# Mask of the local scores by ScalarE, value products by turns, weights and a batch's projections earlier, one activation table set

**Profiler page.** How to read it: one execution, slowest core, us unless ns; L and a number is a source line. 1 busy time by engine, 2 the same in 40 slices (tenths; PEclk the granted TensorE clock), 3 DMA queues, 4 the chain that set the end, 5 groups by cost and what they waited for, 6 DMA issues and landing times.

```text
span 1965.2 us, 48899 instructions
## 1 busy us (share of the span) xinstructions
PE 1820.4 (93%) x20152; PEld 1032.1 (53%) x20152; DVE 1702.2 (87%) x1743; ACT 1548.5 (79%) x2588; POOL 1242.8 (63%) x915
## 2 busy tenths in 40 slices
PE   5899978589999999999999999999999999999986
PEld 1233323345656656565666555655665656555653
DVE  4888963799989999989999899998999989999964
ACT  0355655688988899889988898888988988899852
POOL 2111101677778777877787678777877778778731
PEclk7799988889999999999999999999999999999999
DMA  3111220000000000100000000000000010000000
GB/s 87 47 60 51 79 72 30 1 2 2 5 31 26 2 2 13 31 12 18 2 13 7 28 26 2 13 7 28 26 2 13 4 31 2 2 2 13 2 2 22
DMA packets 27140, 40.23 MB, mean 20 GB/s; under 512 B 4480, under 2 KB 19072, under 8 KB 26928
## 3 DMA queue, kind: packets, MB, share of 16 engines
q1 hardware_dynamic: 26928, 37.20, 6.1%
HBM read 32.80 MB, written 4.39 MB: 19 GB/s over the span
## 4 chain that ended last, share of the span: by engine, by line
PE 68%; ACT 13%; DVE 9%; DMA 4%; issue 4%; POOL 2%; SPq 1%; DVEq 0%; POOLq 0%; ACTq 0%
PE ps_o L1069 14%; PE ps_g L1014 12%; PE ps_g L1057 8%; PE ps_s L1045 5%; PE ps_g L1023 5%; PE ps_f L1103 4%; PE ps_g L1099 3%; PE ps_f L1109 3%; ACT qk L1207 3%; PE ps_o L361 3%; PE ps_s L344 2%; PE ps_g L339 2%; ACT Pl L1236 2%; PE ps_s L1039 2%; ACT qT L1229 2%
## 5 line engine op out<-in xcount | busy, mean ns | idle before, releaser
L1014 PE MATMUL ps_g<-wqk,xs 128*128 128x512 f32 x768 | 418.8, 630 | 46.3 <-ACT xs L1191 24.4
L900 POOL TENSOR_TENSOR rsin<-qk,scaled_tab 128x1024 f32<-128x1024 f32 x192 | 452.1, 2378 | 0.0
L1069 PE MATMUL ps_o<-zT,M 128*128 128x256 f32 x1536 | 349.3, 380 | 0.0
L1069 PEld LDWEIGHTS ps_o<-zT,M 128*128 128x128 f32 x1536 | 289.5, 190 | 71.7 <-issue 34.2
L1023 PEld LDWEIGHTS ps_g<-ident,rot 128*128 128x128 f32 x1536 | 195.0, 144 | 212.6 <-issue 156.8
L911 POOL TENSOR_TENSOR step<-guess 128x32 f32<-128x32 f32 x96 | 106.9, 1114 | 282.3 <-ACT guess L1216 282.3
L1207 ACT COPY qk<-ps_g 128x512 f32<-128x512 f32 x384 | 228.2, 595 | 72.2 <-PE ps_g L1014 61.4
L1241 ACT COPY zT<-ps_g 128x512 f32<-128x512 f32 x384 | 197.1, 600 | 68.8 <-PE ps_g L1057 67.6
L1023 PE MATMUL ps_g<-ident,rot 128*128 128x128 f32 x1536 | 235.9, 278 | 2.9 <-ACT xnT L1254 2.9
L1370 DVE TENSOR_TENSOR rcos<-qk,scaled_tab 128x2048 f32<-128x2048 f32 x96 | 223.7, 2330 | 10.2 <-DVE rot L1384 0.5
L1384 DVE TENSOR_TENSOR rot<-rcos,rn 128x2048 f32<-128x2048 f32 x96 | 230.5, 2401 | 0.0
(11 more groups left out here) (142 smaller groups left out, 3070.2 us busy)
## 6 DMA issues: line engine op xcount, KB each, us to landing
wqk<-in_wqk SPq DMA_DIRECT2D x24, 256.0 KB, 4.5
Q<-q_parts SPq DMA_DIRECT2D x48, 96.0 KB
K<-k_parts SPq DMA_DIRECT2D x48, 96.0 KB
wvT<-in_wvT SPq DMA_DIRECT2D x6, 512.0 KB, 3.3
wo<-in_wo SPq DMA_DIRECT2D x6, 512.0 KB, 4.3
scaled_tab<-in_tab SPq DMA_DIRECT2D x24, 128.0 KB, 2.1
w<-in_w SPq DMA_DIRECT2D x6, 341.0 KB, 3.1
q_parts<-part SPq DMA_DIRECT2D x4, 384.0 KB, 2.6
```

The lines of the kernel that those rows point to most:

```text
L900: nc.gpsimd.tensor_tensor(r4[:, :, :, e, :], n4[:, :, :, 1 - e, :], sin[:, :, :, e, :].broadcast_to([128, 2, H, DH // 2]), ALU.mult).then_ ...
L1014: nc.tensor.matmul(bank_g("qk", T, j)[:], xs[:, it % 2, W + 128 * t:W + 128 * t + 128], wqk[:, S * j:S * j + S], start=True, stop=True).th ...
L1069: last = nc.tensor.matmul(ps_o[:, 0:256], M[(it // B) % 2][:, h, :], zT[:, h, 256 * half:256 * half + 256], start=h == 0, stop=h == H - 1)
```

**Timings so far.**

| what | value |
|---|---|
| time, median of 3 | 1964.11 us (1963.84 to 1977.39) |
| the profiled execution: time, span | 1967.22 us, 1965.2 us |
| TensorE, VectorE, ScalarE, GpSimd busy | 93%, 87%, 79%, 63% |
| chain that ended last: TensorE, ScalarE, VectorE | 68%, 13%, 9% |
| mask products (L1039), start of the first and the last | 377.5 us, 1900.0 us |
| TensorE clock granted, mean | 0.963 of full |

**Reference program.**

```python
def ref_attention(x, ...):                # stage 1, 16 heads of 8
    ct_q = x @ Wd_q + b;  ct_kv = x @ Wd_kv + b
    query = heads(ct_q @ Wu_q + b) + heads(rope(ct_q @ Wq_r + b))
    key = heads(ct_kv @ Wu_k + b) + heads(rope(x @ Wk_r + b))
    value = heads(ct_kv @ Wu_v + b)
    attn = softmax(query @ key.T / 12)    # over all 512 keys
    return (attn @ value) @ Wo + b

def attn_layer(x, Wqkv, qs, ks, Wo):      # stage 2, 16 heads of 64
    q, k, v = split(x @ Wqkv)
    q, k = l2norm(q) * qs, l2norm(k) * ks
    q = q * cos * scale + rotate_half(q) * sin * scale
    k = k * cos / scale + rotate_half(k) * sin / scale
    # window of 32 queries, the 64 keys of its own and the last window
    sim = where(masked, -max, 8 * q @ k.T)
    return (softmax(sim) @ v) @ Wo

def ffn_layer(x, g, bln, W1, b1, W2, b2):
    a, gate = split(layernorm(x, g, bln) @ W1 + b1)
    return a * gelu(gate) @ W2 + b2

x = layernorm(x + ref_attention(x))
y = x
for i in range(6):
    y = attn_layer(shift_tokens(y), ...) + y
    y = ffn_layer(shift_tokens(y), ...) + y
out = layernorm(x + y)
```

**Patch.** The scores' banks of tile T+1 are filled with the mask by two ScalarE copies in slot T, and TensorE adds the score products to them; only tile 0 keeps the two mask products. ScalarE's activation tables are named: the set that has both logarithm and exponential is loaded at the start and after each group of Gelu gates. The products of M come in two slots of a layer rather than four, two banks at a time, with the row halves by turns. In the dense stage the weights of the first local layer are loaded at the start rather than in the last batch, the second batch's projections follow those of the first batch at once, and the stacked queries are loaded before the keys' parts are stored.

```diff
@@ -22,6 +22,7 @@
 SS_SCALE = 65536.0
+LN_EXP = "natural_log_exp_and_others"
 FI = int(D * 4 * 2 / 3)
@@ -201,19 +202,29 @@
-            def stack(b, g):
-
+            def stack_q(b, g):
                 h = slice(4 * g, 4 * g + 4)
                 if g == 0:
-                    for k in range(2):
-                        sp.wait_ge(s_scr[k], 16 * (b + 1))
+                    sp.wait_ge(s_scr[0], 16 * (b + 1))
                 if not (isinstance(b, int) and b == 0):
...
                     sp.dma_start(Q9[24 * pa:24 * pa + 24, h, :], src).then_inc(s_stack[g], 16)
-                    src = k_parts[bass.ds(b, 1), :, :, h, :].rearrange("o b d h s -> (o b d) (h s)")
+
+            def stack_k(b, g):
+                h = slice(4 * g, 4 * g + 4)
+                if g == 0:
+                    sp.wait_ge(s_scr[1], 16 * (b + 1))
+                if not (isinstance(b, int) and b == 0):
+                    sp.wait_ge(s_scored, G * (b - 1) + g + 1)
+                src = k_parts[bass.ds(b, 1), :, :, h, :].rearrange("o b d h s -> (o b d) (h s)")
+                for pa in range(3):
                     sp.dma_start(K9[24 * pa:24 * pa + 24, h, :], src).then_inc(s_stack[g], 16)
+
+            def stack(b, g):
+                stack_q(b, g)
+                stack_k(b, g)
@@ -229,14 +240,18 @@
             sp.dma_start(brow[:], a["brow"].rearrange("(o r) n -> o r n", o=1).broadcast_to([128, 2, 128])).then_inc(s_w, 16)
+            sp.wait_ge(a_full, 1)
+            load_x(1, x_b, s_x)
+            local.load_first()
             store_parts(0, 0)
+            sp.wait_ge(s_const, 4)
+            stack_q(0, 0)
             store_parts(0, 1)
-            sp.wait_ge(s_const, 4)
-            stack(0, 0)
+            stack_k(0, 0)
...
                 for g in range(G):
-                    if g == 0 and new:
+                    if g == 0 and new and old:
                         sp.wait_ge(s_part, 2 * (b + 1))
@@ -252,8 +267,6 @@
                         stack(b + 1, 0)
-                    if isinstance(b, int) and (b, g) == (B - 1, 0):
-                        local.load_first()
@@ -400,6 +413,11 @@
             project_v()
+            project_x(1)
+            copied = project_latents()
+            for k in range(2):
+                for n in range(3):
+                    project_q_or_k(k, n, copied)
             pe.wait_ge(s_const, 4)
@@ -426,13 +444,14 @@
                             sum_values(bv, gv, values_at.index(j), exps_written)
-                        if new:
+                        if new and old:
                             if (g, j) == (0, 0):
...
                                 project_q_or_k(g, j - 5, copied)
+                        if new:
                             if (g, j) == (3, 7):
@@ -471,6 +490,8 @@
             take_latents()
+            take_x()
+            take_latents()
@@ -601,6 +622,9 @@
             take_v(0)
+            for k in range(2):
+                for n in range(3):
+                    rotate(1, k, n)
@@ -667,7 +692,7 @@
     it, t = divmod(T, NT)
-    return (it // B + 1, it % B) if t == 3 and 0 <= it < NIT and it // B + 1 < DEPTH else None
+    return (it // B + 1, it % B // 2) if t == 3 and 0 <= it < NIT and it % 2 and it // B + 1 < DEPTH else None
@@ -701,7 +726,8 @@
         if next_values(T):
-            use(g, "m", *next_values(T))
+            for e in range(2):
+                use(g, "m", *next_values(T), e)
         for it, half, part in out_chunks(T):
@@ -780,6 +806,7 @@
         st_done, mv_done, var_done, rstd_done = sem("stats_done"), sem("mv_done"), sem("var_done"), sem("rstd_done")
+        seeded = sem("scores_seeded")
         shift_done, nmr_done, hid_done = sem("mean_scaled"), sem("nmr_done"), sem("gates_done")
@@ -828,7 +855,7 @@
                 else:
-                    sp.wait_ge(g_full, gi["m", layer - 1, 3] + 1)
+                    sp.wait_ge(g_full, gi["m", layer - 1, 1, 1] + 1)
                 load(layer, "wvT")
@@ -840,7 +867,6 @@
                 for t in range(NT):
-                    sp.wait_ge(ld["tab"], 16 * t)
                     load_table(0, t)
@@ -884,7 +910,7 @@
                     pool.wait_ge(ld["scales"], 16 * (layer + 1))
-                pool.wait_ge(ld["tab"], 16 * (NT * layer + t + 1))
+                pool.wait_ge(ld["tab"], 16 * (NT * layer + t + 1) if layer else 16 * NT)
                 nc.gpsimd.tensor_tensor(st[:, t, :], st[:, t, :], scales[:], ALU.mult).then_inc(tab_made, 1)
@@ -993,17 +1019,19 @@
-            def value_weights(layer, chunk):
-
-                if chunk == 0:
+            def value_weights(layer, part):
+
+                if part == 0:
                     pe.wait_ge(ld["wvT"], 16 * (layer + 1))
                     pe.wait_ge(ld["wo"], 16 * (layer + 1))
-                ps = bank_g("m", layer, chunk)
-                rows = slice(64 * (chunk // 2), 64 * (chunk // 2) + 64)
+                ps = [bank_g("m", layer, part, e) for e in range(2)]
                 for i in range(4):
-                    j = 4 * (chunk % 2) + i
-                    last = nc.tensor.matmul(ps[:, 128 * i:128 * i + 128], wvT[rows, j, :], wo[rows, j, :], start=True, stop=True)
-                last.then_inc(g_full, 1)
+                    j = 4 * part + i
+                    for e in range(2):
+                        rows = slice(64 * e, 64 * e + 64)
+                        last = nc.tensor.matmul(ps[e][:, 128 * i:128 * i + 128], wvT[rows, j, :], wo[rows, j, :], start=True, stop=True)
+                        if i == 3:
+                            last.then_inc(g_full, 1)
@@ -1033,10 +1061,11 @@
                 pe.wait_ge(g_free, gi["qkT", T, 3] + 1)
-                if T:
-                    pe.wait_ge(sub_done, T)
-                for e in range(2):
-                    nc.tensor.matmul(ps_s[:, e], ident_b[:], mask[:, 0 if t == 0 else 1, :, :], start=True, stop=False, skip_group_check=True)
+                if T == 0:
+                    for e in range(2):
+                        nc.tensor.matmul(ps_s[:, e], ident_b[:], mask[:, 0, :, :], start=True, stop=False, skip_group_check=True)
+                else:
+                    pe.wait_ge(seeded, T)
                 for j in range(8):
@@ -1063,7 +1092,7 @@
                     if it // B:
-                        pe.wait_ge(g_free, gi["m", it // B, 3] + 1)
+                        pe.wait_ge(g_free, gi["m", it // B, 1, 1] + 1)
                     bank_o("attn", it, half)
@@ -1196,9 +1225,10 @@
-            def take_value_weights(layer, chunk):
-                nc.scalar.copy(M[layer % 2][:, 4 * chunk:4 * chunk + 4, :],
-                               full_g("m", layer, chunk)[:].rearrange("p (h n) -> p h n", h=4)).then_inc(g_free, 1)
+            def take_value_weights(layer, part):
+                for e in range(2):
+                    nc.scalar.copy(M[layer % 2][:, 8 * e + 4 * part:8 * e + 4 * part + 4, :],
+                                   full_g("m", layer, part, e)[:].rearrange("p (h n) -> p h n", h=4)).then_inc(g_free, 1)
@@ -1230,6 +1260,13 @@
                 nc.scalar.copy(xw[:, T % 2], full_g("x", T)[:, 0:256].rearrange("p (k d) -> p k d", k=2)).then_inc(g_free, 1)
+
+            def seed_scores(T):
+                act.wait_ge(sub_done, T)
+                src = mask[:, 0 if T % NT == 0 else 1]
+                for e in range(2):
+                    last = nc.scalar.copy(ps_s[:, e], src)
+                last.then_inc(seeded, 1)
@@ -1282,9 +1319,12 @@
                     take_x(T)
+                if is_tile(T) and is_tile(T + 1):
+                    seed_scores(T + 1)
                 if gates is not None:
...
                         gate(gates, k)
+                    act.preload_act_table_set(LN_EXP)
                 if next_values(T):
@@ -1524,7 +1564,7 @@
         def _(act):
-            act.preload_act_table(ACT.Exp)
+            act.preload_act_table_set(LN_EXP)
             local.scalar(act)
```

**Outcome.** Change in run time: -2.5%.

The changed kernel takes 1918.37 us (median; 1917.67 to 1923.08) against 1965.9 us for the kernel before: ratio 0.9752, 95% interval 0.971 to 0.9793. The profiled execution has a span of 1916.9 us, 48.3 us less than before.

A forecast was written before the change was run, and what follows sets the result against it. It took TensorE, busy 1228.87 of 1260 us in the steady stretch, as the bound, VectorE close behind. Savings of 40 us (mask), 8 (value products) and 2 (start) made 50 us: 1914 us, 8 in 10 between 1884 and 1944.

The forecast's parts named there:

- The start: Dense stage: early projections and weights loaded at the start were counted together as 2 us saved.
- the early projections: Dense stage: second batch's projections fill TensorE's gap while it waits for the stacked parts, worth some 6 us.
- the weight loads: Dense stage: 3 MB of weights now move ahead of the stacked parts and may give back the whole 6 us.
- The mask: Local tiles: two mask matmuls, 0.54 us per tile, leave TensorE's chain; 51 us over 95 tiles, counted as 40 us.
- TensorE sets each slot: Steady run of tiles: the chain of waits goes through TensorE almost without a gap, busy 1228.87 of 1260 us.
- the two engines would wait for each other: Steady stretch: with TensorE needing 1186 us and VectorE 1176, more mutual waiting; 40 of 51 us counted.
- The value products: Value products, 1.09 us for each of 20 chunks: row halves by turns may overlap, saving 5 to 11 us, counted 8.
- The way to the other side: ScalarE in every tile: loads stay, 1.2 us more work, late evictions put 71 us on chain; 1985 us; slower 0.04.

**Why the prediction came out right, and with what errors.**

The prediction said 50 us less, 1914 us, within 1884 to 1944; measured were 48 us less (1965.9 to 1918.4 us). The total is right, but by luck: one term was too high by 15 us, one by 8, and one too low by some 22. The measured outcome has two causes of like size. The mask written by ScalarE together with the one table set took 24.8 us (alone in the kernel before: 1967.0 to 1942.1 us). The other parts took the remaining 24 us (1942.1 to 1918.4 us), and 17 us of these come from loading the first local layer's weights at the start (with them loaded late again the changed kernel took 1935.4 us). In the two profiled executions the dense stage, up to the first mask product, went from 377.5 to 344.5 us and the local stage from 1524.5 to 1507.6 us, but the length of the dense stage varies by over 10 us between executions of one program.

- **The start, counted as 2 us, gave some 24 us.** The prediction saw the early projections fill an idle stretch (forecast 6 us) and let the weight loads eat that up. The step that failed was to look at where the 3 MB of weights go and not at the place they leave. There they stood in the sync engine's queue ahead of the stacked query and key parts, and with a wait between the tables the queue took 14 us (239.1 to 253.1 us) to get to the loads that TensorE needed next; TensorE stood still for 10.9 us in one piece. Loading the weights late again in the changed kernel brought a wait of 13.2 us back at this place and cost 17 us by the medians. At the new place the weights delay the first score product by 0.8 us. What is left for the early projections, the split loads and the value products together is 7 us, which is not clear of the noise (1942.1 us with mask and set alone, 1935.4 us with all but the early weights; runs from 1938.3 to 1943.1 and from 1929.9 to 1941.9 us); the forecast of 6 us for the projections is neither refuted nor shown.
- **The mask, counted as 40 us, gave 25 us.** The mechanism was right: the products of 0.54 us leave TensorE, the copies fit in the time of the table loads, and they are done 3.5 to 6.2 us before the scores need them. The term was mis-sized because TensorE's 98% busy time and a chain running through it almost without a gap were read as "TensorE sets each slot". VectorE had 60.6 us of work in a batch (four tiles, four slots) of 64.06 us and waited for TensorE in just two places (1.41 and 0.87 us). The mask and the table set alone won 0.54 us in the slots with a wait, nothing in the other two. Taking 1.07 us per tile from VectorE (the keys' sine part left out) with TensorE's work unchanged saved 36.6 us, which a kernel paced by TensorE alone can't show; and with VectorE so lightened, the mask's 0.54 us appeared in the second slot too. The prediction did say that the two engines would wait for each other, but took off 11 us for it where 26 us of 51 us were lost. The Trainium skill, "Perfetto Trace Analysis", at its head, says that matmul busy time is a bad metric of how close a kernel is to roofline, its limit on this chip, because matmuls are pipelined. That the figure misleads is seen here too: beside 98% of busy time, half of the saving was stopped by another engine.
- **The value products, counted as 8 us, gave nothing.** They do overlap, and fully: 16 records in 1.16 us where 8 took 1.16 us. That takes some 11 us from TensorE over ten slots. But they lie in the fourth slot, which VectorE sets at 15.53 us before and after. Alone they made no difference that was measured (ratio 1.0018, 0.9996 to 1.004). The local stage even got longer with them in the profiles, from first to last maxima by 3.3 us in the kernel before (1522.4 to 1525.7 us) and by 6 us where mask and set were there already (1498.3 us, against 1504.5 us both in the changed kernel and with its weights loaded late again, two kernels that differ from it in the dense stage too). In the same pairs TensorE's waits for the next layer's query and key weights grew by 8.0 us (13.6 to 21.6) and by 6 us (18.1 to 24.0 and 23.8), in five or six waits at the layer changes. So the loss sits there; why these waits grow, and whether it is clear of noise, is not shown.
- **The way to the other side** was said to be table loads that stay, with 1985 us. With the mask moved and the loads kept the kernel took 1966.2 us, as long as before (1972.0 us in the same runs, ratio 0.9993). The mechanism came as described: ScalarE was busy for 61.7 us of a batch of 63.75 us, and TensorE's waits for its evictions of the weighted values grew from 7.5 to 33.1 us. The price was too high: the prediction took 71 us for it, and it cost the mask's 25 us.

What stays open: how the early weights' 17 us divide between the waits for the tables and the issue of the other loads (some 6 and 8 us of queue time), and where the part above the 11 to 13 us of the jam arises; what the early projections and the split loads are worth, neither of which was undone alone; and the longer waits at the layer changes named above.

**What to carry to other kernels.**

Before pricing work taken from the busiest engine, go through the second busiest in order of time and mark its waits for the first: here the saving was won there, in two slots of four, and not in the other two. When loads move, look at the queue they leave too: here loads with waits between them held up what stood behind them by 14 us. Room for moved work can come from removed table loads: the two parts together gave 25 us, the moved work alone gave none. And where a stage varies by over 10 us from one execution to the next, the worth of a part is taken from medians, or from the one stretch in which it acts, and not from two stage lengths.

**What the hardware showed beyond expectation.**

- Matmuls of 64 rows that alternate between the two row halves and write to different banks ran in pairs: 16 records of 272 ns in 1.16 us, against 8 in 1.16 us when all used one half. The Trainium skill, "TensorEngine Tiling (Array Packing)", in "Theoretical Speedup", gives up to 2 times where one dimension is 64 or less; the trace shows the whole of it.
- A table load took 1.283 us in each of its records, before and after. The Trainium skill, "ScalarE: Activation LUTs", in "What ACT_TABLE_LOAD costs", has the same 1283 ns, and 1380 ns of a drain with it. No such drain shows in this kernel: the next activation starts 1.29 us after the load (1042.90 to 1044.19 us), and the logarithm and exponential of a tile with their two loads take 2.98 us up to the squares that follow, without the loads 0.44 us.
- ScalarE's copy of a 128x512 bf16 mask into PSUM took 0.642 us on average, against 0.595 us for an f32 copy of this size out of PSUM, and score products could be added to what ScalarE had written there. In this kernel the mask products of tile 0 had written these banks before; whether it works without them was not tried.
